# Rows of the routed experts turned by the DMA instead of by TensorE and VectorE

### Which function is being tuned?

```python
xb = flat.astype(jnp.bfloat16)          # N tokens x 512, N = 16*257
wg, wu, wd = (w.astype(jnp.bfloat16) for w in (w_gate, w_up, w_down))   # 8 experts, hidden 352
ge = jnp.einsum('nh,eih->nei', xb, wg)
ue = jnp.einsum('nh,eih->nei', xb, wu)
he = jax.nn.sigmoid(ge) * ue
de = jnp.einsum('nei,ehi->neh', he, wd)
routed = (comb.astype(jnp.bfloat16)[:, :, None] * de).astype(jnp.float32).sum(axis=1)
return x + shared_out + routed          # comb: weights of the two chosen experts, else 0
```

### What does the change do?

The buffer for rows as they lie in memory, the PSUM bank, the four transposes on TensorE and the copy on VectorE are gone. SyncE issues for each tile four DMA transposes, each of 128 rows by 128 columns, from memory straight into the turned layout. The turned tiles have four buffers (before: four for the rows and two for the turned tile), and a buffer is refilled once the gate and up matmuls of the tile in it are done (before: once its rows were turned). The gate and up matmuls wait for the four transfers of their tile.

```diff
-        rows_in = sb("expert_rows", [P, ROWS_AHEAD, FEATURES], BF16)
-        rows_t = sb("expert_rows_t", [P, 2, KC, P], BF16)
+        rows_t = sb("expert_rows_t", [P, ROWS_AHEAD, KC, P], BF16)
...
-            rows_bank = rpsum("expert_rows_bank", [P, 1024], BF16)
...
                 def read(i):
                     first = sp.value_load(table[i:i + 1, 0:1], min_val=0, max_val=ROWS - P)
                     if i >= ROWS_AHEAD:
-                        sp.wait_ge(rows_turned_b, i - ROWS_AHEAD + 1)
-                    sp.dma_start(rows_in[:, i % ROWS_AHEAD, :],
-                                 xs[bass.ds(first, P), :]).then_inc(rows_read[i % ROWS_AHEAD], 16)
+                        sp.wait_ge(gu_done_b, i - ROWS_AHEAD + 1)
+                    for k in range(KC):
+                        sp.dma_start_transpose(rows_t[:, i % ROWS_AHEAD, k, :],
+                                               xs[bass.ds(first, P), k * P:(k + 1) * P]).then_inc(
+                                                   rows_read[i % ROWS_AHEAD], 16)
...
                 for step in range(ROUTED_TILES + 3):
-                    i = step
-                    if i < ROUTED_TILES:
-                        pe.wait_ge(rows_read[i % ROWS_AHEAD], 16 * (i // ROWS_AHEAD + 1))
-                        if i:
-                            pe.wait_ge(rows_t_done, i)
-                        for k in range(KC):
-                            ins = nc.tensor.transpose(rows_bank[:, k * P:(k + 1) * P],
-                                                      rows_in[:, i % ROWS_AHEAD, k * P:(k + 1) * P], ident_b[:])
-                        ins.then_inc(rows_turned_b, 1)
                     i = step - 1
                     if 0 <= i < ROUTED_TILES:
                         first = held[i] * HIDDEN
-                        pe.wait_ge(rows_t_done, i + 1)
+                        pe.wait_ge(rows_read[i % ROWS_AHEAD], 16 * KC * (i // ROWS_AHEAD + 1))
...
-                                ins = nc.tensor.matmul(gu_b[:, i % 2, x, 0:HIDDEN], rows_t[:, i % 2, k, :],
+                                ins = nc.tensor.matmul(gu_b[:, i % 2, x, 0:HIDDEN], rows_t[:, i % ROWS_AHEAD, k, :],
...
                 for step in range(ROUTED_TILES + 2):
-                    i = step
-                    if i < ROUTED_TILES:
-                        dve.wait_ge(rows_turned_b, i + 1)
-                        if i >= 2:
-                            dve.wait_ge(gu_done_b, i - 1)
-                        nc.vector.tensor_copy(rows_t[:, i % 2].rearrange("p k n -> p (k n)"),
-                                              rows_bank[:, 0:FEATURES]).then_inc(rows_t_done, 1)
```

More of the change, by code:

```diff
@@ L1472, in phase_experts @@
         rows_read = [sem(f"expert_rows_in_{k}") for k in range(ROWS_AHEAD)]
-        rows_turned_b = sem("expert_rows_turned")
-        rows_t_done = sem("expert_rows_t_stored")
         gu_done_b = sem("routed_gate_up_done")
```

### Where does the old version spend its time?

The page is one execution under the profiler, slowest core; times in us unless marked ns, Lnnn a source line. Parts: engine busy times, 40 slices in busy tenths (PEclk is TensorE's granted clock), DMA queues, the critical chain, the costliest instruction groups (busy, mean ns, idle before and its releaser), DMA issues. The chain is left out here.

```text
span 1545.3 us, 28831 instructions
## 1 busy us (share of the span) xinstructions
PE 1398.7 (91%) x9957; PEld 1106.5 (72%) x9957; DVE 849.1 (55%) x2168; ACT 678.0 (44%) x1508; POOL 546.6 (35%) x525
## 2 busy tenths in 40 slices
PE   0788898999999999999999988698898989999998
PEld 0788576888888888888888857476676755555675
DVE  7999535555555555555555543345445444555454
ACT  4566436445555555545455432234334324444100
POOL 3888511111111111111111117466666612222674
PEclk9999998999999999999999968898998999999998
DMA  8000399000000000000000108510110133332464
GB/s 228 1 1 2 134 385 385 22 0 0 0 0 0 0 0 0 0 0 0 0 0 0 39 1 171 121 48 28 41 41 28 49 111 104 108 106 97 128 216 142
DMA packets 71692, 105.75 MB, mean 68 GB/s; under 512 B 7824, under 2 KB 56144, under 8 KB 71360
## 3 DMA queue, kind: packets, MB, share of 16 engines
q1 hardware_dynamic: 57872, 69.80, 13.6%
q0 software_dynamic: 13744, 34.94, 8.1%
HBM read 48.79 MB, written 64.59 MB: 73 GB/s over the span
## 5 line engine op out<-in xcount | busy, mean ns | idle before, releaser
L1011 ACT ACTIVATE prob<-scores,neg_max 128x257 f32<-128x257 f32 x256 | 119.5, 472 | 206.8 <-DVE neg_max L1120 206.3
L495 POOL TENSOR_TENSOR ln_pair<-ln_square 128x512 f32<-128x512 f32 (+1 forms) x33 | 42.6, 1291 | 368.3 <-ACT ln_square L517 368.1
L822 PE MATMUL bank<-qkv_input_hi,qk_weights_hi 128*128 128x256 f32 x512 | 160.9, 314 | 1.5 <-DVE qkv_input_lo L1178 1.5
L458 PE MATMUL s4d_acc<-mix,prod_re 128*128 128x128 f32 (+1 forms) x512 | 100.9, 279 | 55.6 <-DVE mix L422 44.6
L822 PE MATMUL bank<-qkv_input_hi,qk_weights_lo 128*128 128x256 f32 x512 | 145.4, 284 | 0.0
L822 PE MATMUL bank<-qkv_input_lo,qk_weights_hi 128*128 128x256 f32 x512 | 145.1, 283 | 0.0
L822 PEld LDWEIGHTS bank<-qkv_input_hi,qk_weights_hi 128*128 128x128 f32 x512 | 97.6, 191 | 31.4 <-issue 30.2
L458 PEld LDWEIGHTS s4d_acc<-mix,prod_re 128*128 128x128 f32 x512 | 78.8, 194 | 57.5 <-issue 44.6
L565 POOL TENSOR_TENSOR ln_out<-ln_centred,ln_inv 128x1024 f32<-128x1024 f32 x16 | 37.9, 2370 | 231.8 <-PE bank L841 209.8
L1120 DVE TENSOR_REDUCE neg_max<-scores 128x2 f32<-128x514 f32 x128 | 88.3, 690 | 34.7 <-PE scores L740 33.5
L460 PE MATMUL s4d_acc<-mix,prod_im 128*128 128x128 f32 (+1 forms) x512 | 100.0, 277 | 0.0
(11 more groups left out here) (313 smaller groups left out, 3720.9 us busy)
## 6 DMA issues: line engine op xcount, KB each, us to landing
expert_rows_by_region<-zeros SPq DMA_DIRECT2D x34, 1024.0 KB, 10.7
expert_rows<-expert_rows_by_region SPq DMA_DIRECT2D x72, 128.0 KB, 2.0
expert_out_by_tile<-expert_out POOLq DMA_DIRECT2D x72, 128.0 KB, 2.0
out<-store SPq DMA_DIRECT2D x32, 256.0 KB, 2.6
coef<-in_x SPq DMA_DIRECT2D x4, 1024.0 KB, 15.3
gate<-in_gate POOLq DMA_DIRECT2D x4, 704.0 KB, 10.5
up<-in_up POOLq DMA_DIRECT2D x4, 704.0 KB, 22.7
kept_normed<-normed_ring SPq DMA_DIRECT2D x5, 512.0 KB, 2.6
```

Of the source, the lines that this page charges most:

```text
L458: nc.tensor.matmul(out, prod_re[:, half, k].rearrange("p a b -> p (a b)"), moving, start=True, stop=False)
L495: nc.gpsimd.tensor_tensor(self.pair[:, :, 0:w], src[:, 0:2], src[:, 2:4], ALU.add).then_inc(self.pair_done, 1)
L822: ins = nc.tensor.matmul(proj[:, query, :], ws[:, which, k, cols], xs[:, k, :], start=(k == 0 and n == 0), stop=(k == KC - 1 and n == 2))
L1011: nc.scalar.activation(prob[:, u % 2, hh, :], scores[:, u % 2, hh, 0:KEYS], ACT.Exp, bias=neg_max[:, u, hh:hh + 1], accum_out=denom[:, u, ...
```

### How long did it take before?

| what | value |
|---|---|
| time, median of 3 runs | 1550.17 us (1548.57 to 1552.94) |
| the profiled execution: its own time | 1547.48 us |
| the profiled execution: span | 1545.3 us |
| busy over the span: TensorE, VectorE, ScalarE, GpSimd | 91%, 55%, 44%, 35% |
| first and last transpose of gathered rows (L1731) | start at 1254.3 and 1431.0 us |
| mean granted clock of TensorE over the span | 0.963 |

### What did the forecast say?

SyncE's queue was to become the bound at 3.1 us a tile, four transposing transfers at 0.65 us plus 0.5 us, against TensorE's 2.54 us: 72 x (3.1 - 2.54) = +40 us, 1590 us, range 1523 to 1735 us.

### Faster or slower?

The kernel now needs 15.0% more time.

The kernel became slower: 1781.81 us (1780.21 to 1783.2) against 1549.37 us before, ratio 1.1501, 95% interval [1.147, 1.1533]. The profiled execution has a span of 1779.6 us. The forecast was 1590 us, with 1523 to 1735 us as the range: the change went the way that was forecast, by far more than the range allows.

What follows compares the result with a forecast made beforehand.

Steps and rivals of the forecast that it cites:

- TensorE bounds the routed tiles before the change: Routed tile stage before: TensorE busy 166.26 of 170 us at clock 1.00, 2.54 us a tile.
- SyncE's queue becomes the new bound, not the engines that move the data, and nothing is given back later: Routed tiles: SyncE's queue needs 3.1 us a tile, TensorE idles before gate and up matmuls, later stages recover nothing; +40 us.
- A transposing transfer costs the queue 0.65 us: SyncE's queue, routed tiles: estimated 0.65 us for each of four transposing transfers, so 3.1 us a tile.
- plain transfers at 0.43 us each: SyncE's queue: three plain transfers in a row issued in 1.28 us; four a tile would take 1.71 us.
- 128 pieces of 256 bytes, each to be turned: Each 32 KB transposing transfer: four times as many pieces a tile as before, each turned, so dearer than a plain one.
- The upper side of the range: 1.1 us each, so 4.9 us a tile: SyncE's queue: transposes at half the plain transfer's 2.0 us, giving +170 us.
- Load of the row number and waits: 0.5 us a tile: SyncE's queue, each tile: row number load plus wait for a buffer, estimated 0.5 us beside the four transfers.
- Without the transposes TensorE needs 2.15 us a tile, and the kernel takes 1522 us if the rows always arrive in time: Routed tiles: TensorE stays the bound, 72 tiles save 28 us; chance of faster by over 0.3%: 0.30.
- 0.39 us: TensorE, each routed tile: time of the four transposes, taken to leave its path when removed.
- this rival: Routed tiles: transposes pass at plain rate or faster, TensorE bounds at 2.15 us, 1522 us; chance of faster by over 0.3%: 0.30.

### Why was the prediction wrong?

The prediction was 1590 us, with 1523 to 1735 us as the range; the kernel after took 1781.81 us and the kernel before 1549.37 us.

The main cause of the outcome: each transposing transfer holds SyncE's queue for 1.15 us, whether it turns 64, 128 or 512 rows, and the change issues four of them a tile. With their gaps and the load of the row number a tile takes 5.6 to 5.8 us of this queue, where TensorE needed 2.54 us. With four plain transfers of the same blocks in their place, which turn nothing, the kernel took 1571.22 us. Turning only half of the rows in each transfer left the time at 1779.42 us; asking for as many bytes with one transposing instruction of 512 rows, at a fixed address, gave 1537.68 us.

Point by point:

- **TensorE bounds the routed tiles before the change.** Right: it was busy for 166.26 of 170 us there.
- **SyncE's queue becomes the new bound, not the engines that move the data, and nothing is given back later.** Right. The queue has 21% of the span in the chain of waits, the DMA engines are busy for 0.18 of the stage, and the stage behind the tiles is unchanged (111 and 110 us).
- **A transposing transfer costs the queue 0.65 us.** This is the step that failed, a term of the sum that was mis-sized. It was taken from plain transfers at 0.43 us each, with half as much again for the small pieces and the turning. Measured: 1.15 us, and 1.27 us with the gaps between two of them. A plain one of the same block takes 0.33 us, and 0.51 us with its gaps. The 0.43 us were those of another line; the plain reads of the expert rows themselves held the queue for 0.33 us in the kernel before as well. The difference of 1.27 - 0.65 = 0.62 us, four times a tile and 72 times, is 179 of the 192 us between the forecast of 1590 us and the measured 1781.81 us.
- **The reason given for the added cost: 128 pieces of 256 bytes, each to be turned.** Wrong. With 64 pieces the instruction took 1146 ns, with 128 it took 1150 ns and with 512 it took 1157 ns. The cost belongs to the instruction and not to its pieces; why a transposing one holds the queue for longer than a plain one, no run shows.
- **The upper side of the range: 1.1 us each, so 4.9 us a tile.** The duration was nearly right, but by luck: it was half of a plain transfer's latency of 2.0 us, and no run ties the two. The instructions between two transfers were missing there (0.12 us each time), and so were the instructions that last up to 2.25 us. This sum gives 1720 us, and the prediction gives no reason for the 15 us up to 1735 us.
- **Load of the row number and waits: 0.5 us a tile.** Near: 0.68 us, without any wait.
- **Without the transposes TensorE needs 2.15 us a tile, and the kernel takes 1522 us if the rows always arrive in time.** Too hopeful. With one transfer of 512 rows a tile the rows did arrive in time, and a tile took 2.4 us, the kernel 1537.68 us. The transposes held only 0.23 us of TensorE's chain and not 0.39 us, and about 0.1 us came back as a gap ahead of the next transposes. What fills that gap was not tested. The range of the prediction starts at 1523 us, 1 us above this rival's own 1522 us.

The Trainium skill, "VectorE: DVE Perf Modes", section "The three transpose paths", lists 1309 ns for a 128x128 bf16 transpose by DMA against 390 ns on TensorE. The trace agrees with the first figure as a rate: transfers start 1.27 us apart on the queue. It does not agree with the second: one transpose of the gathered rows on TensorE took 218 ns in the kernel before. Taken as the price of each transfer the 1309 ns would have given 4 x 1.309 = 5.2 us a tile and, by 72 x (5.2 - 2.54), an estimate of about 1740 us, still under the measured 1781.81 us.

The Trainium skill, "Advanced Engine Details and Errata", section "X-Bar Transpose (TRN2)", states that transpose DMAs are as fast as regular DMAs. For the data in flight the runs bear that out: counted from the start of the instruction a block lands after 2.3 us against 1.7 us, and of this the instruction itself is 1.15 us against 0.33 us, so that 1.15 us and 1.4 us are left. For the queue that issues them it does not hold here: 1.15 us against 0.33 us. The measurement decides.

### What carries over to other kernels?

Price a transfer twice: what its bytes cost the DMA engines, and what its instruction costs the queue that issues it. Many small transfers in a loop can be bound by the second, as here, and the busy share of the DMA engines (0.18 of the time here) doesn't show it; look at the timeline of the issuing engine. When a kind of instruction is new to a kernel, an old kind's duration is no bound for it, and with a fixed price the question is how few instructions can ask for the same bytes. And take what a removed operation is worth from the chain of work, not from its busy time: pipelined matmuls overlap their neighbours.

### What did the runs show of the hardware that was not expected?

- A transposing transfer from memory holds SyncE's queue for 1.15 us with 64, 128 or 512 rows of 256 bytes (medians of 1146, 1150 and 1157 ns; the one of 512 rows had a fixed address), a plain one of 128 such pieces for 0.33 us.
- One transposing transfer of 128 KB lands 2.7 us after its instruction starts, one of 32 KB after 2.3 us: four times the data for 0.4 us.
- TensorE's granted clock was lower where it was idle for longer: 1.00 (2.4 GHz) with 166.26 us busy of 170 us before, 0.68 (part of the time at 1.2 GHz) with 102.01 of 170 us after, 0.86 with 99.52 of 150 us in the kernel with two transposing transfers a tile, and 1.00 again with four plain ones (126.30 of 150 us) and with one transposing one (141.45 of 150 us). TensorE waited for the rows of all 72 tiles after the change, so its lower speed was not what bounded the stage.
